# Weights of the closing FFN moved to SyncE's queue, and GpSimd's work in the last loop redistributed

## The chip, the cores and the metric

One core of one Trainium2 chip runs the whole program; the metric is the device time in microseconds (us) of one execution. It is given as the median of three runs, and one more execution was profiled. Engines are named TensorE (PE in the rows, PEld its weight loads), VectorE (DVE), ScalarE (ACT), GpSimd (POOL) and SyncE (SP, whose queue issues most transfers; SPq and ACTq stand for the issuing side of SyncE and ScalarE).

## The reference

The input is an image of 384 x 384 tokens with 128 channels, in float32. Two residual blocks follow each other, cut here to what matters:

```python
# block 1: triangular mixing of the normalised image
xn    = layer_norm(ln_c(x)) * a + b
left  = (xn @ Wl + bl) * sigmoid(xn @ Wlg + blg)
right = (xn @ Wr + br) * sigmoid(xn @ Wrg + brg)
gate  = sigmoid(xn @ Wog + bog)
out   = einsum('bkjd,bkid->bijd', left, right) / 384
x     = x + (layer_norm(out) * gate) @ Wo + bo
# block 2: 64 experts, each picks its 8 tokens of all 147456
t      = ln_t(tokens(x))
probs  = softmax(t @ gate_w.T + gate_b, over tokens)
v, i   = top_k(probs, 8) per expert
pooled = sum over experts' picks of t[i] * v            # (64, 128)
h      = gelu(pooled @ weight1 + bias1)                 # 64 x (128 x 512)
o      = h @ weight2 + bias2                            # 64 x (512 x 128)
x      = tokens(x) + scatter_add(i, o * v)
```

Each expert has its own weights, 16.8 MB for each of the two products of block 2.

## The kernel before, in words

The program has four parts, written out by hand for every engine with semaphores; each engine runs its own list of instructions in order, and loops are real loops on the engines.

**Stage 1** (144 steps of 1024 tokens) normalises, projects and stores left, right and gate to memory. **Stage 2** (128 channels) forms the mixing products on TensorE, stores the result (`mixed_d`), and sums the statistics of its normalisation. Ahead of **stage 3** VectorE splits these statistics into rows (`stat_d`, three stores by SyncE), which `load_parts` brings back step by step (`statrow`).

**Stage 3**, the last loop, has again 144 steps `s` of two halves `h` of 512 tokens. For a step, SyncE loads the mixed values and the gate (`load_mixed`, two transfers of 512 KB), the rows of statistics (`load_parts`, 36 KB) and the input (`load_x3`, 512 KB), and stores the sum (`store_result`, 512 KB); buffers are double, so the load of step s + 2 waits for GpSimd's product of step s (`s_g3`). TensorE's `outer` spreads the rows; VectorE's `weighted` multiplies and adds (L1103); GpSimd's `gate` multiplies by the gate, half by half (L686); TensorE's `project` applies Wo; VectorE's `residual` finishes the first half (L1114); ScalarE's `scale_rest` scales the second (L886), and GpSimd's `residual_rest` adds the input to it (L692, 512 columns). Then the second normalisation: `statistics3` (VectorE, L1123), `moments3` (VectorE, L1132), `scales` (GpSimd's power instruction, L709), `normalise` (ScalarE, L904). TensorE transposes and forms the experts' logits, ScalarE copies between them (`copy_transposed`) and sums exponentials (`exponentials`, L876), whose shift GpSimd's `negate_max` makes (L698); VectorE's `best_values` and `best_places` (L1141, L1147) keep 8 candidates a step, which GpSimd's `keep` copies away each second step (L702, L703).

The helpers `pairs` and `quads` write the first and last steps out and put the rest in a loop. One engine's steps are shifted against another's: while VectorE does the residual of step s, it does the weighted product of s + 1, the statistics of s - 1 and the best values of s - 3.

The first FFN weights (`w1_sb`) fill the `arena`, the large buffer that stages 1 and 2 no longer use in stage 3; its last eighth still holds the loop's sums. So ScalarE's loop is cut into 29 loops with one load of 512 KB between them (`load_w1`, L868), 28 in all, and the last four follow the loop.

**The tail** is a chain: VectorE finds each expert's 8 picks (with one transfer, `pack_hi`, and one, `rowpick`, on the way), GpSimd gathers their rows, they are pooled, and TensorE runs the first FFN product (L1429, 16 groups `j` of 4 experts), Gelu, and the second (L1442). SyncE issues the small transfers of the chain and the loads of the second weights: two groups ahead of the chain's end, the other 14, of 1024 KB, into places of `w1_sb` as the first product releases them (`load_w2`, L566; it counts `s_h1`). GpSimd clears windows for the second product (`win2`), half of them as soon as the first product has finished its first two groups. At the end rows are scattered into the output.

## Time and profile before

| what | value |
|---|---|
| three runs | 2879.32, 2885.48, 2883.23 us; median 2883.23 |
| the profiled execution, its own time | 2879.22 us |
| its span, first to last instruction | 2877.5 us |
| stage 3, by GpSimd's first and last L709 | 1887.2 to 2758.1 us |
| mean granted clock of TensorE | 0.975 of full speed |

The span is what the profile's rows divide; the time of the same execution is 1.7 us longer. In the rows an engine's line is followed by the tile that it writes and those that it reads, with shapes (partitions x columns) and how many instructions are merged into the row. Instructions of one engine overlap by some hundredths of a microsecond, so the start of the next is a better end than start plus length. Brackets say how long the engine was idle ahead of the row, and what ended it.

### The profile page before, as it was taken

The page shows a single profiled execution, that of the slowest core. Times are in us where ns is not written, and L with a number is a line of the kernel's source. Part 1 is how long each engine was busy: PE and PEld are TensorE (multiplying, and loading weights), DVE is VectorE, ACT ScalarE, POOL GpSimd, SP SyncE. Part 2 cuts the span into 40 slices and gives each one's busy share as a digit, 9 for nine tenths or more (in the row PEclk, how much of TensorE's full clock was granted, in tenths as well). Part 3 has the DMA queues.
Part 4 walks back from the last instruction along what each step waited for, and adds up shares of the span by engine and source line. Part 5 has one row for each costly group of instructions (what it writes and reads, how often), then busy time and mean ns, then how long its engine had stood idle before and what let it go on. Part 6 is the DMA issues. An engine that isn't in the chain of part 4 may idle for free.

```text
span 2877.5 us, 65085 instructions
## 1 busy us (share of the span) xinstructions
PE 2605.2 (91%) x14998; PEld 2144.7 (75%) x15070; DVE 2411.0 (84%) x4715; ACT 2254.2 (78%) x4283; POOL 1833.9 (64%) x1920
## 2 busy tenths in 40 slices
PE   7999999999999999999999999589899899988935
PEld 6888888888888887888888888566666666666623
DVE  6777777777777776999999999979899999988962
ACT  6888888888888887787778888568888888888840
POOL 7888888888888887000000000089999999999941
PEclk9999999999999999999999999789999999999978
DMA  5777777777776776999999999699999999999946
GB/s 197 273 270 266 268 273 270 268 265 272 272 269 263 272 272 248 327 332 329 320 324 332 332 331 337 229 336 374 364 365 373 366 373 365 372 355 359 365 147 214
DMA packets 281642, 873.08 MB, mean 303 GB/s; under 512 B 29710, under 2 KB 82080, under 8 KB 281600
## 3 DMA queue, kind: packets, MB, share of 16 engines
q1 hardware_dynamic: 270160, 854.87, 80.6%
q10 hardware_dynamic: 10800, 17.21, 2.0%
q0 software_dynamic: 640, 0.54, 0.2%
q8 instruction: 14, 0.23, 0.0%
q14 instruction: 28, 0.23, 0.0%
HBM read 492.97 MB, written 379.52 MB: 303 GB/s over the span
## 4 chain that ended last, share of the span: by engine, by line
PE 46%; DMA 18%; DVE 9%; issue 9%; POOL 8%; ACT 6%; SPq 3%; DVEq 1%; POOLq 0%; ACTq 0%
PE banks L1307 35%; DMA arena<-left_d 10%; DMA work<-gate_d 5%; PE banks L1296 4%; PE banks L1342 4%; POOL arena L686 3%; POOL arena L692 2%; ACT work L904 2%; PE banks L1393 2%; POOL rs L709 2%; ACT arena L828 2%; DMA work<-in_x_dram 1%; DVE bn L1123 1%; DVE arena L1114 1%; DVE arena L1041 1%
## 5 line engine op out<-in xcount | busy, mean ns | idle before, releaser
L1307 PE MATMUL banks<-x_parts,w_parts 128*128 128x512 f32 x4320 | 1067.4, 398 | 3.4 <-POOL x_parts L624 3.4
L1307 PEld LDWEIGHTS banks<-x_parts,w_parts 128*128 128x128 f32 x4320 | 791.2, 188 | 165.3 <-POOL x_parts L624 3.8
L1342 PE MATMUL banks<-left_parts,right_parts 128*128 128x384 f32 x3456 | 633.2, 342 | 58.4 <-ACT arena L829 51.0
L1342 PEld LDWEIGHTS banks<-left_parts,right_parts 128*128 128x128 f32 x3456 | 608.5, 191 | 82.8 <-issue 79.0
L982 DVE SCALAR_TENSOR_TENSOR arena<-banks,cols,arena 128x512 f32<-128x512 f32 x576 | 406.5, 747 | 247.4 <-ACT arena L794 244.3
L904 ACT ACTIVATE work<-arena,rs 128x128 f32<-128x128 f32 x1152 | 352.6, 388 | 126.6 <-POOL rs L709 126.6
L673 POOL DMA_DIRECT2D coef<-yt x3 | 1.5, 518 | 690.0 <-DVE yt L1033 690.0
L1375 PE MATMUL banks<-wo_sb,arena 128*128 128x128 f32 x2304 | 395.5, 300 | 6.3 <-DVE arena L1114 6.3
L686 POOL TENSOR_TENSOR arena<-arena,work 128x512 f32<-128x512 f32 x288 | 360.4, 1274 | 56.6 <-DVE arena L1103 56.2
L1375 PEld LDWEIGHTS banks<-wo_sb,arena 128*128 128x128 f32 x2304 | 359.9, 192 | 45.6 <-issue 16.7
L624 POOL TENSOR_TENSOR x_parts<-xn,x_parts 128x512 fp32r<-128x512 f32 x288 | 372.1, 1292 | 6.6 <-ACT x_parts L782 6.6
L618 POOL TENSOR_SCALAR arena<-arena,bn,rs 128x128 f32<-128x128 f32 x432 | 365.9, 856 | 0.5 <-POOL rs L611 0.5
L611 POOL TENSOR_TENSOR rs<-vv,mhalf 128x8 f32<-128x8 f32 x144 | 239.1, 1660 | 164.5 <-DVE vv L965 164.5
L800 ACT ACTIVATE arena<-banks,cols 128x512 f32<-128x512 f32 x288 | 198.5, 689 | 180.2 <-PE banks L1307 180.2
L1393 PE MATMUL banks<-yt,gate_t 128*64 128x512 f32 x576 | 214.0, 613 | 77.4 <-ACT yt L895 77.3
L972 DVE TENSOR_SCALAR arena<-arena,bn,rs 128x128 f32<-128x128 f32 x720 | 259.7, 438 | 5.7 <-POOL rs L611 5.4
L1376 PE MATMUL banks<-coef,statrow 128*128 128x128 bf16 x1152 | 253.4, 220 | 0.0
L709 POOL TENSOR_TENSOR rs<-vv,mhalf 128x8 f32<-128x8 f32 x144 | 237.6, 1650 | 6.5 <-DVE vv L1132 3.0
L811 ACT CAST right_parts<-arena 128x1152 fp32r<-128x1152 f32 x128 | 148.6, 1161 | 116.0 <-DMA arena<-right_d 88.4
L1103 DVE SCALAR_TENSOR_TENSOR arena<-work,cols,banks 128x512 f32<-128x512 f32 x288 | 201.0, 739 | 34.7 <-DMA work<-gate_d 19.8
L782 ACT ACTIVATE xn<-banks,cols 128x512 f32<-128x512 f32 x288 | 224.2, 779 | 2.0 <-PE banks L1296 2.0
L782 ACT ACTIVATE x_parts<-banks,cols 128x512 fp32r<-128x512 f32 x288 | 222.6, 773 | 0.0
(180 smaller groups left out, 4180.8 us busy)
## 6 DMA issues: line engine op xcount, KB each, us to landing
arena<-in_x_dram SPq DMA_DIRECT2D x144, 512.0 KB, 3.4
left_d<-arena SPq DMA_DIRECT2D x144, 512.0 KB, 2.6
right_d<-arena SPq DMA_DIRECT2D x144, 512.0 KB, 3.4
gate_d<-arena SPq DMA_DIRECT2D x144, 512.0 KB, 4.2
arena<-right_d SPq DMA_DIRECT2D x128, 576.0 KB, 5.7
arena<-left_d SPq DMA_DIRECT2D x128, 576.0 KB, 6.7
mixed_d<-arena SPq DMA_DIRECT2D x128, 576.0 KB, 4.3
work<-mixed_d SPq DMA_DIRECT2D x144, 512.0 KB, 4.8
```

What stands on the lines that cost most here:

```text
L618: last = nc.gpsimd.tensor_scalar(xhat[:, b, t], xin[:, b, t], mean_of(b, t), rs[:, b, t:t + 1], ALU.subtract, ALU.mult)
L624: nc.gpsimd.tensor_tensor(x_parts[:, LO, b, c], xn[:, b, c], x_parts[:, HI, b, c], ALU.subtract).then_inc(s_lo, 1)
L686: nc.gpsimd.tensor_tensor(gated[:, b, h], gated[:, b, h], gt[:, b, h], ALU.mult).then_inc(s_g3, 1)
L709: nc.gpsimd.tensor_tensor(rs[:, b], vv[:, b], mhalf[:, 0:2 * TILES], ALU.pow).then_inc(s_n3, 1)
L782: last = nc.scalar.activation(dst, ps[c][:, :], ACT.Identity, bias=cols[:, B_COL:B_COL + 1], scale=cols[:, A_COL:A_COL + 1])
L904: last = nc.scalar.activation(ys[:, b, h, c], summed[:, b, h, c], ACT.Copy, scale=rs[:, b, k:k + 1])
L972: last = nc.vector.tensor_scalar(xhat[:, b, t], xin[:, b, t], mean_of(b, t), rs[:, b, t:t + 1], ALU.subtract, ALU.mult)
L982: nc.vector.scalar_tensor_tensor(out=dst[:, b, CHUNK * c:CHUNK * (c + 1)], in0=ps[bank][:, :], scalar=cols[:, col:col + 1], in1=sig[:, c], ...
L1307: last = nc.tensor.matmul(ps[2 + k][:, :], w_parts[:, wq, k], x_parts[:, xq, b, c], start=((wq, xq) == TERMS[0]), stop=((wq, xq) == TERMS[ ...
L1342: last = nc.tensor.matmul(ps[NT * b + t][:, 0:GRID], lr_parts[RIGHT][:, rq, b, k, t * P:(t + 1) * P], lr_parts[LEFT][:, lq, b, k], start=( ...
L1375: nc.tensor.matmul(ps[2 + h][:, tok], gated[:, b, h, tok], wo_sb[:, :], start=True, stop=False)
L1393: nc.tensor.matmul(ps[6 + b][EXPERTS * h:EXPERTS * (h + 1), :], gate_t[:, :], yt[:, b, h], start=True, stop=True).then_inc(s_l3, 1)
```

## The change

1. *SyncE loads all FFN weights.* The cuts in ScalarE's loop go. SyncE issues the first 2 MB of the first weights behind the loads of step 142, the next 12 MB after the last store, the rest when the loop's buffers are free, and behind them the second weights: three groups ahead (the third in `statrow`), the other 13 one by one as `s_h1` counts each group of the first product, which now runs in order. The transfers of the chain (packed candidates, picks, their places) are issued by ScalarE. GpSimd clears the second half of the windows after the whole first product.
2. *GpSimd's step.* `residual_rest` leaves the first 128 of 512 columns to VectorE (`add_rest`, at the end of VectorE's step). `negate_max` goes to ScalarE, at the start of its step. The variances (`moments3`) come from VectorE to GpSimd (`variances`), just ahead of the power instruction.
3. *Rows of statistics* for steps 1 and 2 are loaded after the first of the three stores instead of after the last.
4. ScalarE's loop writes out three pairs of steps ahead instead of two.

The diff, cut to its core (new semaphores and their start values are left out):

```diff
                 s = 2 * i + b
                 sp.wait_ge(s_r3, mark(1, s, 1))
                 sp.wait_ge(s_ra, mark(1, s, 1))
+                sp.wait_ge(s_da, mark(1, s, 1))
                 settle(sp, s_tick_sp)
                 sp.dma_start(out[s], late_arena[:, 1, b].rearrange("p h (c d) -> p (h c) d", c=TILES)).then_inc(s_ost[b], 16)
+
+            w1_view = weight1[:, 0:DIM, :].rearrange("(g j) p n -> j p g n", g=BANDS)
+
+            def load_w1(n):
+                for j in range(2 * n, 2 * n + 2):
+                    sp.dma_start(w1_sb[:, j], w1_view[j]).then_inc(s_w1[n], 16)
...
                         store_result(*halves_of(*shifted4(j, r, -1)))
                     if in_range4(j, r, 1, STEPS):
                         load_x3(*halves_of(*shifted4(j, r, 1)))
+                    if isinstance(j, int) and 4 * j + r == STEPS - 2:
+                        load_w1(0)
 
             load_mixed(0, 0)
             load_mixed(0, 1)
...
-                    load_parts(0, 0)
+                    for r in range(3):
+                        load_parts(0, r)
             sp.wait_ge(s_stst, 16 * NT)
-            for r in range(1, 3):
-                load_parts(0, r)
             quads(sp, STEPS, stage3, drain=1)
 
 
+            for n in range(1, WLOADS - 1):
+                load_w1(n)
+
...
-            load_w2(0)
-            sp.wait_ge(s_pack, 1)
...
-            for n in range(1, WLOADS):
-                sp.wait_ge(s_h1, n + 1)
-                load_w2(n)
+            load_w1(WLOADS - 1)
+            for j in range(SIDE):
+                if j >= W2_EARLY:
+                    sp.wait_ge(s_h1, j - W2_EARLY + 1)
+                load_w2(j)
...
             def residual_rest(i, b):
                 pool.wait_ge(s_x3[b], 16 * (i + 1))
                 pool.wait_ge(s_zr, mark(1, 2 * i + b, 1))
-                half = late_arena[:, 1, b, 1]
-                nc.gpsimd.tensor_tensor(half, half, wv[:, 2, b, 1], ALU.add).then_inc(s_ra, 1)
-
-            def negate_max(i, b):
-                pool.wait_ge(s_e3, mark(1, 2 * i + b - 2, 1))
-                pool.wait_ge(s_m3, mark(2, 2 * i + b, 1))
-                settle(pool, s_tick_pool)
-                nc.gpsimd.tensor_scalar(negmax[:, b], mx[:, b, 0:1], -1.0, 0.0, ALU.mult, ALU.add).then_inc(s_k3, 1)
+                rest = late_arena[:, 1, b, 1, WHOLE * P:]
+                nc.gpsimd.tensor_tensor(rest, rest, wv[:, 2, b, 1, WHOLE * P:], ALU.add).then_inc(s_ra, 1)
 
             def keep(i):
                 pool.wait_ge(s_m3, mark(2, 2 * i + 1, 2))
                 nc.gpsimd.tensor_copy(cand[:, bass.ds(2 * i, 2), :], mx[:, :, :])
                 nc.gpsimd.tensor_copy(cidx[:, bass.ds(2 * i, 2), :], ix[:, :, :]).then_inc(s_q3, 1)
 
+            def variances(i, b):
+                s = 2 * i + b
+                pool.wait_ge(s_bn, mark(1, STEPS + s, 1))
+                pool.wait_ge(s_n3, mark(1, s - 1, 1))
+                settle(pool, s_tick_pool)
+                nc.gpsimd.tensor_scalar(over_tiles(vv[:, b]), bn[:, b, :, :, SQUARES], 1.0 / DIM, EPS,
+                                        ALU.mult, ALU.add).then_inc(s_v3, 1)
+
             def scales(i, b):
                 s = 2 * i + b
                 pool.wait_ge(s_v3, mark(1, s, 1))
                 pool.wait_ge(s_y3, mark(2, s - 2, 2))
+                settle(pool, s_tick_pool)
                 nc.gpsimd.tensor_tensor(rs[:, b], vv[:, b], mhalf[:, 0:2 * TILES], ALU.pow).then_inc(s_n3, 1)
 
             def stage3(i):
...
-                    if in_range(i, b, -4, STEPS):
-                        negate_max(*shifted(i, b, -4))
-                        if b:
-                            keep(i - 2)
+                    if in_range(i, b, -1, STEPS):
+                        variances(*shifted(i, b, -1))
+                    if b and in_range(i, b, -4, STEPS):
...
-            def load_w1(n):
-                j, first = n // 2, BANDS // 2 * (n % 2)
-                some = slice(first, first + BANDS // 2)
-                act.dma_start(w1_sb[:, j, some], w1_view[j, :, some]).then_inc(s_w1, 16)
-
+            def negate_max(i, b):
+                s = 2 * i + b
+                act.wait_ge(s_m3, mark(2, s, 1))
+                act.wait_ge(s_e3, mark(1, s - 1, 1))
+                nc.scalar.activation(negmax[:, b], mx[:, b, 0:1], ACT.Copy, scale=-1.0).then_inc(s_k3, 1)
...
+                    if in_range(i, b, -4, STEPS):
+                        negate_max(*shifted(i, b, -4))
...
-            cuts = [lambda n=n: load_w1(n) for n in range(4 * (WLOADS - 1))]
-            pairs(act, STEPS, stage3, drain=2, cuts=cuts)
...
+            pairs(act, STEPS, stage3, drain=2, lead=3)
...
+            act.wait_ge(s_pack, 1)
+            act.dma_start(pack_hi[:, :], pack[EXPERTS:2 * EXPERTS, :]).then_inc(s_hi, 16)
...
+            act.wait_ge(s_pick, 1)
+            for hh in range(2):
+                for kind in range(2):
+                    act.dma_start(rowpick[EXPERTS * hh:EXPERTS * (hh + 1), kind, :],
+                                 pick[:, kind, hh:TOP:2],
+                                 allow_slow_non_contiguous=True).then_inc(s_rows, 16)
...
+            def add_rest(i, b):
+                dve.wait_ge(s_zr, mark(1, 2 * i + b, 1))
+                some = late_arena[:, 1, b, 1, 0:WHOLE * P]
+                nc.vector.tensor_tensor(some, some, wv[:, 2, b, 1, 0:WHOLE * P], ALU.add).then_inc(s_da, 1)
+
             def statistics3(i, b, h):
                 summed_by = (s_r3, s_ra)[h]
                 dve.wait_ge(summed_by, mark(1, 2 * i + b, 1))
+                if not h:
+                    dve.wait_ge(s_v3, mark(1, 2 * i + b - 2, 1))
+                if h:
+                    dve.wait_ge(s_da, mark(1, 2 * i + b, 1))
+                settle(dve, s_tick_dve)
                 for q in range(TILES // 2):
                     last = nc.vector.bn_stats(six(bn[:, b, TILES // 2 * h + q]), two_tiles(summed[:, b, h, 2 * q:2 * q + 2]))
                 if h:
                     last.then_inc(s_bn, 1)
-
-            def moments3(i, b):
-                s = 2 * i + b
-                dve.wait_ge(s_bn, mark(1, STEPS + s, 1))
-                dve.wait_ge(s_n3, mark(1, s - 2, 1))
-                settle(dve, s_tick_dve)
-                nc.vector.tensor_scalar(over_tiles(vv[:, b]), bn[:, b, :, :, SQUARES], 1.0 / DIM, EPS,
-                                        ALU.mult, ALU.add).then_inc(s_v3, 1)
...
-                        moments3(*shifted(i, b, -1))
...
+                    if in_range(i, b, 0, STEPS):
+                        add_rest(i, b)
...
-            pe.wait_ge(s_w1, 16 * 2 * SIDE)
-
-            order = (WLOADS - 1,) + tuple(range(WLOADS - 1))
-            for n in order:
-                for j in (2 * n, 2 * n + 1):
-                    for g in range(BANDS):
-                        last = nc.tensor.matmul(ps[2][BAND * g:BAND * (g + 1), :], win1[:, g, BAND * j:BAND * (j + 1)],
-                                                w1_sb[:, j, g], start=(j == 2 * order[0]), stop=(j == 2 * order[-1] + 1))
+            for j in range(SIDE):
+                pe.wait_ge(s_w1[j // 2], 32)
+                for g in range(BANDS):
+                    last = nc.tensor.matmul(ps[2][BAND * g:BAND * (g + 1), :], win1[:, g, BAND * j:BAND * (j + 1)],
+                                            w1_sb[:, j, g], start=(j == 0), stop=(j == SIDE - 1))
                 last.then_inc(s_h1, 1)
...
```

In GpSimd's list, in a step written out behind its loop, the order before was this (`rcol` is the scale of the coming step, `arena<-arena,work` the gate product at L686 and the residual at L692, `rs` the power instruction):

```order
L681 COPY rcol<-late 128x8
L686 TENSOR_TENSOR arena<-arena,work 128x512 x2
L698 TENSOR_SCALAR negmax<-mx 128x1
L702 COPY late<-mx 128x16
L703 CAST late<-ix 128x16
L709 TENSOR_TENSOR rs<-vv,mhalf 128x8
L692 TENSOR_TENSOR arena<-arena,work 128x512
```

And after the change, with the variances (`vv`) between the gate products and the power instruction:

```order
L686 COPY rcol<-late 128x8
L691 TENSOR_TENSOR arena<-arena,work 128x512 x2
L709 TENSOR_SCALAR vv<-bn 128x8
L701 COPY late<-mx 128x16
L702 CAST late<-ix 128x16
L717 TENSOR_TENSOR rs<-vv,mhalf 128x8
L697 TENSOR_TENSOR arena<-arena,work 128x384
```

The negation is gone, the variances stand ahead of the two copies, and the residual has 384 columns. VectorE's list, in a step written out behind its loop, before (`banks` are accumulators of TensorE, `bn` the statistics):

```order
L1103 SCALAR_TENSOR_TENSOR arena<-work,cols,banks 128x512 x2
L1123 BN_STATS bn<-arena 128x6 x4
L1132 TENSOR_SCALAR vv<-bn 128x8
L1114 SCALAR_TENSOR_TENSOR arena<-banks,rcol,work 128x128 x4
L1141 MAX mx<-banks 128x8
L1147 MAX_INDEX ix<-mx,banks 128x8
L1103 SCALAR_TENSOR_TENSOR arena<-work,cols,banks 128x512 x2
```

and after:

```order
L1109 SCALAR_TENSOR_TENSOR arena<-work,cols,banks 128x512 x2
L1139 BN_STATS bn<-arena 128x6 x4
L1120 SCALAR_TENSOR_TENSOR arena<-banks,rcol,work 128x128 x4
L1149 MAX mx<-banks 128x8
L1155 MAX_INDEX ix<-mx,banks 128x8
L1128 TENSOR_TENSOR arena<-arena,work 128x128
L1109 SCALAR_TENSOR_TENSOR arena<-work,cols,banks 128x512 x2
```

The variances behind the statistics are gone, and an addition of 128 columns whose two operands (`arena`, `work`) lie in SBUF ends the step, ahead of the next weighted product. SyncE's list behind its loop, before (`arena<-in_L_ffn_weight_dram` of 512 columns are FFN weights):

```order
L521 DMA work<-in_x_dram 128x1024
L528 DMA out_dram<-arena 128x1024 x2
L573 DMA work<-in_L_ffn_weight_dram 16x512 x4
L566 DMA work<-in_L_ffn_weight_dram 128x4x512 x2
L576 DMA pack_hi<-pack 64x17
L580 DMA rowpick<-pick 64x4x1 x4
L583 DMA picks_d<-pick 64x8x1
L586 DMA work<-picks_d 128x512
L588 DMA pick_row<-pick 16x16 x4
L566 DMA arena<-in_L_ffn_weight_dram 128x4x512 x14
```

and after:

```order
L529 DMA work<-in_x_dram 128x1024
L543 DMA arena<-in_L_ffn_weight_dram 128x4x512 x2
L537 DMA out_dram<-arena 128x1024 x2
L543 DMA arena<-in_L_ffn_weight_dram 128x4x512 x12
L591 DMA work<-in_L_ffn_weight_dram 16x512 x4
L543 DMA arena<-in_L_ffn_weight_dram 128x4x512 x2
L583 DMA work<-in_L_ffn_weight_dram 128x4x512 x2
L583 DMA statrow<-in_L_ffn_weight_dram 128x4x512
L583 DMA arena<-in_L_ffn_weight_dram 128x4x512 x13
```

Weights now follow the stores at once, and no small transfer of the selection stands between them.

## Rows read from the trace of the kernel before

**Rows 1.** The page: its first line.
```profile
span 2877.5 us, 65085 instructions
```

**Rows 2.** Table by stage: stretch, length, busy time of each engine, clock, DMA, GB/s.
```profile
2100.00:2300.00 200.00, 181.85 (x1232) 132.35 (x1247) 182.35 (x460) 169.11 (x527) 189.69 (x233) 1.00 0.98 368
...
2160.00:2178.00 18.00, 17.05 (x116) 12.35 (x117) 16.94 (x45) 15.73 (x50) 17.62 (x23) 1.00 1.02 401
```

**Rows 3.** Groups by line, 1900 to 2740: busy, mean ns, idle before.
```profile
L709 POOL TENSOR_TENSOR rs<-vv,mhalf 128x8 f32<-128x8 f32 x138 | 227.6, 1650 | 3.4
```

**Rows 4.** Timeline of GpSimd, quiet stretch: start, length, instruction, idle before.
```profile
2148.01 1.65 POOL L709 TENSOR_TENSOR rs<-vv,mhalf 128x8 f32<-128x8 f32 x1
2149.63 1.27 POOL L692 TENSOR_TENSOR arena<-arena,work 128x512 f32<-128x512 f32 x1
2150.84 0.19 POOL L681 COPY rcol<-late 128x8 f32 x1
2151.20 2.50 POOL L686 TENSOR_TENSOR arena<-arena,work 128x512 f32<-128x512 f32 x2 [0.17 <-DVE arena L1103]
2153.67 0.19 POOL L698 TENSOR_SCALAR negmax<-mx 128x1 f32<-128x1 f32 x1
...
2154.09 1.65 POOL L709 TENSOR_TENSOR rs<-vv,mhalf 128x8 f32<-128x8 f32 x1
```

**Rows 5.** Timeline of VectorE in the same stretch.
```profile
2150.39 1.39 DVE L1103 SCALAR_TENSOR_TENSOR arena<-work,cols,banks 128x512 f32<-128x512 f32 x2
2151.69 1.43 DVE L1123 BATCH_NORM_STATS2 bn<-arena 128x6 f32<-128x256 f32 x4
2153.30 0.43 DVE L1132 TENSOR_SCALAR vv<-bn 128x8 f32<-128x8 f32 x1 [0.18 <-DVE bn L1123]
```

**Rows 6.** Timeline around a weight load: GpSimd's power instructions, ScalarE's issue.
```profile
2092.86 1.64 POOL L709 TENSOR_TENSOR rs<-vv,mhalf 128x8 f32<-128x8 f32 x1
...
2094.89 0.39 ACTq L868 DMA_DIRECT2D arena<-in_L_ffn_weight_dram  x1
...
2098.55 1.65 POOL L709 TENSOR_TENSOR rs<-vv,mhalf 128x8 f32<-128x8 f32 x1
...
2105.33 1.65 POOL L709 TENSOR_TENSOR rs<-vv,mhalf 128x8 f32<-128x8 f32 x1
```

**Rows 7.** Waits of GpSimd, 1900 to 2740: us in total, times, longest.
```profile
POOL arena L686 <- DVE arena L1103: 42.1, 94, 1.4
```

**Rows 8.** Timeline of GpSimd at the program's start.
```profile
9.89 3.21 POOL L618 TENSOR_SCALAR arena<-arena,bn,rs 128x128 f32<-128x128 f32 x3 [0.26 <-POOL rs L611]
```

**Rows 9.** One line of the first stage: shortest, median, longest in ns.
```profile
L965 DVE TENSOR_SCALAR vv<-bn x144: 170/172/174, 7.6 to 1119.3; 128x8 f32<-128x8 f32 x144
```

**Rows 10.** Timeline just ahead of the last loop: VectorE and GpSimd.
```profile
1860.23 0.56 DVE L1068 TENSOR_TENSOR arena<-arena 128x384 f32<-128x384 f32 x1
...
1860.40 0.44 POOL L681 COPY rcol<-late 128x8 f32<-128x8 f32 x1 [17.58 <-ACT late L850]
```

**Rows 11.** DMA issues, 1900 to 2750: count, size, median us to landing.
```profile
arena<-in_L_ffn_weight_dram ACTq DMA_DIRECT2D x28, 512.0 KB, 8.2
```

**Rows 12.** Timeline at the loop's start: SyncE's row loads, VectorE's second product.
```profile
1873.27 2.39 SPq L518 DMA_DIRECT2D statrow<-stat_d  x3
...
1876.67 1.41 DVE L1103 SCALAR_TENSOR_TENSOR arena<-work,cols,banks 128x512 f32<-128x512 f32 x2 [5.24 <-issue]
```

**Rows 13.** Timeline of the tail, with one step of the chain (picks).
```profile
2751.41 4.97 SPq L528 DMA_DIRECT2D out_dram<-arena  x2
...
2797.26 1.86 DMA rowpick<-pick
...
2816.14 16.09 PE L1429 MATMUL banks<-arena,yt 128*32 128x512 f32 x128 [0.36 <-DVE yt L1247]
...
2822.00 29.95 SPq L566 DMA_DIRECT2D arena<-in_L_ffn_weight_dram  x14
...
2863.79 0.65 PE L1442 MATMUL banks<-arena 128*32 128x128 f32 x16 [1.90 <-DMA arena<-in_L_ffn_weight_dram]
```

More of the change, by code:

```diff
@@ L36 @@
 CENTRED = 5
+WHOLE = 1
 TOP = 8
@@ L217, in build, with w2_place @@
         statrow = sb("statrow", [P, 4, 2, CHUNK], BF16)
+        W2_EARLY = 3
+        w2_in_rows = statrow[:, :, :, :].rearrange("p r h n -> p (r h n)").bitcast(FP32).rearrange("p (g c n) -> p g c n", g=BANDS, c=HC)
+        def w2_place(j):
+            return w2_in_work[:, j] if j < 2 else w2_in_rows if j < W2_EARLY else w2_in_w1[:, j - W2_EARLY]
         CANDS = STEPS * TOP
@@ L387, in build @@
         s_ra = sem("s_ra")
+        s_da = sem("s_da")
         s_v3 = sem("s_v3")
@@ L398, in build @@
         s_ost = [sem(f"s_ost{b}") for b in range(2)]
-        s_w1 = sem("s_w1")
-        s_w2 = [sem(f"s_w2{n}") for n in range(WLOADS)]
+        s_w1 = [sem(f"s_w1{n}") for n in range(WLOADS)]
+        s_w2 = [sem(f"s_w2{j}") for j in range(SIDE)]
         s_b1 = sem("s_b1")
@@ L1422, in _ @@
             pe.wait_ge(s_pl, 1)
[L1423 to L1430 removed]
+            for j in range(SIDE):
+                pe.wait_ge(s_w1[j // 2], 32)
+                for g in range(BANDS):
+                    last = nc.tensor.matmul(ps[2][BAND * g:BAND * (g + 1), :], win1[:, g, BAND * j:BAND * (j + 1)],
+                                            w1_sb[:, j, g], start=(j == 0), stop=(j == SIDE - 1))
                 last.then_inc(s_h1, 1)
@@ L1435, in _ @@
             pe.wait_ge(s_win, HC)
-            for n in range(WLOADS):
-                pe.wait_ge(s_w2[n], 32)
-                for j in (2 * n, 2 * n + 1):
-                    w2 = w2_in_work[:, j] if n == 0 else w2_in_w1[:, j - 2]
-                    for c in range(HC):
-                        for g in range(BANDS):
-                            last = nc.tensor.matmul(ps[1][BAND * g:BAND * (g + 1), 0:DIM], win2[c][:, g, BAND * j:BAND * (j + 1)],
-                                                    w2[:, g, c], start=(j == 0 and c == 0), stop=(j == SIDE - 1 and c == HC - 1))
+            for j in range(SIDE):
+                pe.wait_ge(s_w2[j], 16)
+                w2 = w2_place(j)
+                for c in range(HC):
+                    for g in range(BANDS):
+                        last = nc.tensor.matmul(ps[1][BAND * g:BAND * (g + 1), 0:DIM], win2[c][:, g, BAND * j:BAND * (j + 1)],
+                                                w2[:, g, c], start=(j == 0 and c == 0), stop=(j == SIDE - 1 and c == HC - 1))
             last.then_inc(s_h2, 1)
```

47 lines of the change are left out of this document (12 added, 35 removed).

## The prediction

> **What bounds the kernel now.** I read the page first, then the table by stage, then the last loop line by line. The profiled execution has a span of 2877.5 us [rows 1] and a time of its own of 2879.22 us, 4.0 us below the median of the three runs (2883.23 us). The change touches the last loop (about 1887 to 2748 us) and what lies on both sides of it, so those parts alone are worked out. In the loop TensorE, VectorE and GpSimd are each busy for over nine tenths, and the transfers for 0.98 of the time at 368 GB/s [rows 2]: everything is close to its limit, and an edit is worth only what the next limit leaves of it.
>
> The step time is counted by GpSimd's power instruction (L709), which comes once a step: 138 of them in 840 us, so **6.09 us a step** [rows 3]. A quiet stretch shows what paces it. GpSimd's L709 starts at 2148.01 and again at 2154.09, 6.08 us with all rows between them nearly touching [rows 4]; every second step has no copies to keep (L702, L703) and takes 5.69, as from 2092.86 to 2098.55 [rows 6]. A quiet pair is 11.77 us, 5.89 a step. VectorE runs without a real gap beside it [rows 5]. So GpSimd and VectorE pace the quiet loop together. The other 0.2 us a step comes after ScalarE has issued one of its 28 loads of first FFN weights: behind the one at 2094.89 the next step takes 6.78 us [rows 6]. What grows there is GpSimd's wait for VectorE's weighted product, which has itself waited for its loads: 42.1 us over the loop, 94 times, 1.4 us at the longest [rows 7].
>
> **The change, part by part.** *GpSimd's step.* Before, from the starts in [rows 4]: power 1.62, residual 1.21, copy 0.15 (the row shows 0.36, of which 0.17 is a wait), two gate products 2.47, the negation with what follows 0.42 where two copies stand in it, else 0.24 (what the sum leaves of the 5.69 of [rows 6]). The residual shrinks from 512 columns to 384. Between the 8-column copy at 0.19 us and the 512-column addition at 1.27 [rows 4] a column costs 2.1 ns, so 128 of them are 0.27 us and the residual falls to about 0.94. The negation (0.19) leaves for ScalarE, busy for 0.85 of the loop [rows 2] and so with 0.9 us a step to spare. In its place come the variances, 0.20 us for so small a tile, and the power behind them must now wait for GpSimd's own result: at the start of the program the same pair of engine and wait cost 0.26 us, the idle time of L618 [rows 8]. That is 0.46, and the two copies hide in it. Sum: 1.62 + 0.94 + 0.15 + 2.47 + 0.46 = 5.64 us.
>
> *VectorE's step* loses the variances. They cost it more than their work: L1132 takes 0.43 us where the like instruction of the first stage took 0.17 [rows 5, 9], and it ends when the gate products end (2153.73 and 2153.70 us [rows 4, 5]). It was held up by GpSimd's instruction. Without it the residual follows the statistics, whose last ends at 2153.12, so about 0.6 us of 5.89 goes, and an addition of 128 columns comes: 0.56 us for 384 columns [rows 10] makes that 0.2 to 0.3. VectorE then needs about 5.5 us, less than GpSimd.
>
> *The price of that addition.* It reads two operands in SBUF while GpSimd works. The loop of before has no such instruction, but the rows just ahead of it do: L1068, an addition of VectorE from 1860.23 to 1860.79, overlaps GpSimd's L681 from 1860.40, and that copy ends at 1860.84 after 0.44 us instead of 0.19 [rows 4, 10]. So one holds the other. VectorE reaches the addition 5.2 to 5.3 us after the start of its weighted product (its whole step of before, 5.89, less the 0.6), when GpSimd is in the power instruction: the gate products start 0.81 us after the weighted one [rows 4, 5], so by the sums above power lies 3.7 to 5.4 us after it. It waits for the end of it and runs ahead of the residual. The Trainium skill (SBUF — State Buffer, Who interferes with whom) says that a VectorE instruction with two SBUF inputs and a GpSimd instruction that reads SBUF lock each other out for a whole instruction; the two overlaps agree, and by a reading without the lock the sum below would be 21 us lower. GpSimd pays between 0.03 us (what the held-up L1132 overhung) and 0.25 (the copy's delay). I take the middle, 0.15: 5.79 us a step. With 0.03 left for odd waits the loop runs at **5.82**.
>
> *Weights out of the loop.* 28 x 512 KB leave it [rows 11]. What remains are four transfers of as much a step (mixed, gate, input, output) and a small one, 2.1 MB, at 5.82 us some 365 GB/s: the rate of today, and below the 401 that a stretch of 18 us held [rows 2]. So the loop's loads should be on time and the 0.2 us a step of [rows 6] goes. Together 6.09 - 5.82 = 0.27 us over 140 steps: **-38 us**. Bounds: 5.64 a step (no price for the addition, -63) and 6.02 (the price 0.25 and half of today's 0.2 of late loads, -10).
>
> *Start of the loop.* The rows of statistics for steps 1 and 2 were issued after the third store had landed, from 1873.27; VectorE's second product, behind TensorE's on those rows, starts at 1876.67 after 5.24 us of idle time [rows 12]. Loaded earlier, it can follow some 4.6 us sooner. But the mixed loads of step 2 stand behind SyncE's wait for the last store, which stays: they go out after one load of rows instead of three, 1.6 us sooner. **-2 us**, between -1.6 and -4.6.
>
> *Tail.* The second FFN product ends on its loads: 14 of 1024 KB, issued from 2822.00, 5.9 us into the first product (2816.14), the last in at 2863.79 [rows 13]. Now three are loaded ahead instead of two, and the fourth may go when the first of 16 groups of the first product is done, about 1.5 us into it (before, four groups were waited for, 5.9 us). A load of 1024 KB at the 401 GB/s of [rows 2] is 2.6 us, so 41.8 us for 14 become 39.2 for 13, and the last is in 40.7 us after the start of the first product, not 47.7: -7.0. GpSimd's clearing of the second half of the windows moves behind the first product and is covered by those loads. Against it: 12 of the first weights' loads, 2.6 us each, now run from the last store (in the row from 2751.41 to 2756.38) to about 2790, and five more loads to about 2805, beside the selection chain. They are in before the first product needs them at 2816. But the transfers of the packed candidates, of the picks (at 2797.26, 1.86 us [rows 13]) and the gather of rows stand on that chain, the first two now from ScalarE, and share the engines with them. A 512 KB load of ScalarE landed after 8.2 us in the loop [rows 11]; that small ones pay for such company no run here shows. Bounds: nothing, and the end of the stream with one load more (picks in by 2807 instead of 2799, +8). I take +5, since three are on the path. **-2 us**, from -7 to +1; the extra pair unrolled ahead of ScalarE's loop executes the same steps and costs nothing.
>
> Sum: 2879.2 - 38 - 2 - 2 = 2837, and with the 4.0 of the median **2841 us**.
>
> **Rivals.**
> 1. *The addition costs nothing.* It finds GpSimd between instructions, 5.67 a step: 0.15 x 140 = 21 us less, **2820**. Against it speaks that GpSimd is hardly ever between two [rows 4].
> 2. *Slower: VectorE comes to the addition late.* If GpSimd has begun its residual by then, the addition waits for its end (0.94), the weighted product starts after it, and the gate product must wait for the first half of that (the 0.81 of [rows 4, 5]): GpSimd idles for about 0.8, 6.44 a step, and the next step begins with the same phase. 0.62 x 140 = 87 us more, **2928**. It decides at 5.4 us after the weighted product's start, and I put VectorE 0.1 to 0.2 ahead of that; once ahead, the phase gives it 0.4 us of slack. Each late load can tip a step over, so some steps will be like this.
> 3. *Transfers bind.* They were busy 0.98 at 368 GB/s [rows 2]. If that is all that the loop's mixture carries, 2.13 MB need 5.80, and some of today's waits for late loads stay: 5.95, 18 us more, **2859**. The Trainium skill (DMA: Bandwidth & Descriptors, Specifications) gives a limit of about 358 GB/s of memory for a core; by an estimate from that page the step would be 5.96 us and the time 2861. The 401 GB/s of [rows 2] speaks against it.
> 4. *No gain in the loop*: GpSimd's relief goes into waits for TensorE, busy 0.91 of the loop [rows 2], and the step stays near 6.07. **2877**, with a tail that gives back its gain 2881.
>
> **How the numbers follow.** Chances: the forecast (2825 to 2855) 0.50, the first rival 0.15, the second 0.10, the third 0.16, the fourth 0.09. A measurement of this kernel tells 0.2% (6 us) from no change. Faster: 0.50 + 0.15 + 0.16 and a part of the fourth, 0.83; same 0.06; slower 0.11. The range goes from 2808 (5.64 a step with the better ends of start and tail) to 2873 (6.02 with the worse), and leaves out the second rival and most of the fourth.
>
> **What the profile after would show.** Power instructions 5.7 to 5.9 us apart all through the loop, without the slow pairs; VectorE's new addition lasting well over 0.3 us on average and ending with the power instruction; GpSimd's residual near 0.94 us; ScalarE without a wait for a negation. Transfers of first weights after the last store, the second product's last load about 41 us after the start of the first, and the picks in some us later. An addition that ends with the residual instead, and gate products that wait 0.8 us, would be the second rival; gate loads of 8 us and more the third; a first product that waits for weights would make the tail's term wrong.

## The result, and the profile after

The changed kernel takes **2870.75 us** (median of 5 runs, 2868.96 to 2871.71) where the kernel before took 2885.48 in the same comparison (5 runs, 2879.32 to 2890.04): a ratio put at 0.9963, 95% interval 0.9946 to 0.998. It is faster, by 15 us between the medians and 11 by the ratio (6 to 16 by its interval), where 42 were forecast: a quarter to a third. The number lies inside the range given (2808 to 2873), at its upper end, and that is luck: of the 38 us that the loop was to give, none came.

The two profiled executions, cut at the same places:

| part | before, us | after, us | difference |
|---|---|---|---|
| up to the first weighted product (1870.0, 1863.3) | 1870.0 | 1863.3 | -6.7 |
| from there to the first power instruction | 17.2 | 12.9 | -4.3 |
| loop, 143 steps between power instructions | 871.0 | 873.0 | +2.0 |
| from the last power instruction to the end | 119.3 | 120.8 | +1.5 |

Hardly anything of the change lies in the first part, and in the profiles of the runs below it ends anywhere from 1863 to 1879 us, so those 6.7 us say nothing. The other three parts add up to -0.8 us. The execution profiled before was as fast as the fastest of its five runs (2879.22 us), the one profiled after the slowest of its five (2871.71), so these two profiles do not show where the 11 to 15 us lie. What failed is the loop: it was to be 38 us shorter. The rows that answer to [rows 2, 3], the first from the list of one line's instructions (count, shortest/median/longest ns, first and last start), the second from the table by stage:

```profile
L717 POOL TENSOR_TENSOR rs<-vv,mhalf x144: 1638/1648/1796, 1876.2 to 2749.2; 128x8 f32<-128x8 f32 x144
```
```profile
2100.00:2300.00 200.00, 181.06 (x1242) 131.93 (x1241) 179.04 (x459) 169.74 (x557) 182.36 (x228) 1.00 0.96 348
```

873.0 / 143 = 6.105 us a step, against 6.091 before. GpSimd is busy for less (182 of 200 us instead of 190), the transfers run at 348 GB/s instead of 368, and no weight loads stand between the steps any more. Instead the steps alternate: 5.70, 6.45, 5.70, 6.45, in 132 of the 143. A timeline of two of them, cut to the rows that matter:

```profile
2214.34 1.65 POOL L717 TENSOR_TENSOR rs<-vv,mhalf 128x8 f32<-128x8 f32 x1 [0.28 <-POOL vv L709]
...
2215.87 0.27 DVE L1128 TENSOR_TENSOR arena<-arena,work 128x128 f32<-128x128 f32 x1
...
2215.95 1.05 POOL L697 TENSOR_TENSOR arena<-arena,work 128x384 f32<-128x384 f32 x1
...
2216.12 2.44 ACT L900 ACTIVATE work<-arena,rs 128x128 f32<-128x128 f32 x8 [1.36 <-POOL rs L717]
...
2218.47 1.04 ACT L891 COPY yt<-banks 128x512 f32<-128x512 f32 x2
...
2219.18 1.46 PE L1402 MATMUL banks<-yt,gate_t 128*64 128x512 f32 x4 [1.03 <-ACT yt L891]
...
2220.04 1.65 POOL L717 TENSOR_TENSOR rs<-vv,mhalf 128x8 f32<-128x8 f32 x1
...
2220.88 0.70 DVE L1149 MAX8 mx<-banks 128x8 f32<-128x512 f32 x1 [0.95 <-PE banks L1402]
...
2221.66 1.00 POOL L697 TENSOR_TENSOR arena<-arena,work 128x384 f32<-128x384 f32 x1
...
2222.42 0.39 DVE L1128 TENSOR_TENSOR arena<-arena,work 128x128 f32<-128x128 f32 x1
2222.73 1.39 DVE L1109 SCALAR_TENSOR_TENSOR arena<-work,cols,banks 128x512 f32<-128x512 f32 x2
2223.55 2.51 POOL L691 TENSOR_TENSOR arena<-arena,work 128x512 f32<-128x512 f32 x2 [0.69 <-DVE arena L1109]
...
2226.02 0.20 POOL L709 TENSOR_SCALAR vv<-bn 128x8 f32<-128x8 f32 x1
...
2226.50 1.65 POOL L717 TENSOR_TENSOR rs<-vv,mhalf 128x8 f32<-128x8 f32 x1 [0.28 <-POOL vv L709]
```

Read along the brackets this is one chain. The power instruction that ends at 2215.99 releases ScalarE's normalisation (L900); behind it on ScalarE stand the copies (L891); TensorE's logits (L1402) wait 1.03 us for them; VectorE's best values (L1149) wait 0.95 for the logits; then come places, addition (L1128) and weighted product (L1109), for which GpSimd's gate product (L691) waits 0.69, the variances, and the power instruction that ends at 2228.15. That is 12.16 us, and between the two power instructions there is one more: the chain takes two steps, **6.08 us each**, whatever GpSimd's own sum is. In the long step the addition also starts inside GpSimd's residual (2221.66 to 2222.66) and lasts 0.39 us instead of 0.27. The waits over the loop, VectorE's and GpSimd's (us in total, times, longest):

```profile
DVE mx L1149 <- PE banks L1402: 60.9, 65, 1.0
```
```profile
POOL arena L691 <- DVE arena L1109: 52.0, 75, 1.0
```

The same chain stands in the kernel before, between the rows of [rows 4, 5]:

```profile
2149.78 2.45 ACT L904 ACTIVATE work<-arena,rs 128x128 f32<-128x128 f32 x8 [0.68 <-POOL rs L709]
...
2152.14 1.04 ACT L895 COPY yt<-banks 128x512 f32<-128x512 f32 x2
2152.85 1.46 PE L1393 MATMUL banks<-yt,gate_t 128*64 128x512 f32 x4 [0.26 <-ACT yt L895]
...
2154.68 0.68 DVE L1141 MAX8 mx<-banks 128x8 f32<-128x512 f32 x1
```

After the change the best values start 0.24 us behind the end of the logits' row (2220.88 and 2219.18 + 1.46). Here they could have started at 2152.85 + 1.46 + 0.24 = 2154.55 and did at 2154.68: **0.13 us of slack**, and no wait in the row that would tell of it. Over the loop (1900 to 2720) the best values never start less than 0.33 us behind the logits, so the chain itself made none of them wait. So the chain was 11.77 - 0.13 = 11.64 us for two steps, or up to 0.07 less: at 2157.07 the gate product starts 0.15 us behind the half of the weighted product that it needs, where 0.08 is the least over the loop. The change adds to it the addition (0.31 from 2222.42 to 2222.73) and, between gate product and power instruction, 0.48 instead of 0.24: 12.12 to 12.19, and 12.16 is measured. That VectorE lost its variances could bring 0.13 us at the most.

### The profile page after: what moved, and what is told of

Its sections match the earlier page's. It is cut to its first block and busy times, and to the rows that moved or that the text cites. A ratio compares the mean times of both kernels' runs of the same rounds, so it can differ in the third digit from the quotient of the medians.

```text
span 2870.0 us, 65801 instructions
## 1 busy us (share of the span) xinstructions
PE 2596.8 (90%) x15070; PEld 2136.9 (74%) x15070; DVE 2395.0 (83%) x4715; ACT 2263.0 (79%) x4427; POOL 1806.9 (63%) x1920
## 5 line engine op out<-in xcount | busy, mean ns | idle before, releaser
L1351 PE MATMUL banks<-left_parts,right_parts 128*128 128x384 f32 x3456 | 624.9, 339 | 58.5 <-ACT arena L837 50.8
L1351 PEld LDWEIGHTS banks<-left_parts,right_parts 128*128 128x128 f32 x3456 | 599.7, 189 | 83.5 <-issue 80.3
L900 ACT ACTIVATE work<-arena,rs 128x128 f32<-128x128 f32 x1152 | 352.5, 388 | 136.5 <-POOL rs L717 136.5
L691 POOL TENSOR_TENSOR arena<-arena,work 128x512 f32<-128x512 f32 x288 | 360.1, 1271 | 64.7 <-DVE arena L1109 64.7
L1402 PE MATMUL banks<-yt,gate_t 128*64 128x512 f32 x576 | 214.5, 615 | 87.2 <-ACT yt L891 84.2
L968 DVE BATCH_NORM_STATS2 bn<-arena 128x6 f32<-128x256 f32 x576 | 207.4, 421 | 6.3 <-DMA arena<-in_x_dram 6.3
```

The source lines that it names most:

```text
L691: nc.gpsimd.tensor_tensor(gated[:, b, h], gated[:, b, h], gt[:, b, h], ALU.mult).then_inc(s_g3, 1)
L900: last = nc.scalar.activation(ys[:, b, h, c], summed[:, b, h, c], ACT.Copy, scale=rs[:, b, k:k + 1])
L1351: last = nc.tensor.matmul(ps[NT * b + t][:, 0:GRID], lr_parts[RIGHT][:, rq, b, k, t * P:(t + 1) * P], lr_parts[LEFT][:, lq, b, k], start=( ...
```

## The experiments

Three theories: the **chain** through the logits; the **lock**, by which VectorE's addition and a GpSimd instruction that reads SBUF hold each other up; and the **transfers**. Each kernel is timed against the kernel before on the same chip. That kernel's own median was 2887 us beside e1 to e4, 2878 beside e5 to e8 and 2888 beside e9 to e12, so rows of different groups compare by their ratios, not by their medians. "Step" is the profiled execution's mean distance of power instructions.

| kernel | median us | ratio to before (95%) | step |
|---|---|---|---|
| changed kernel | 2870.75 | 0.9963 (0.9946 to 0.998) | 6.105 |
| e1 copies first | 2871.13 | 0.994 (0.9919 to 0.996) | 6.065 |
| e2 no addition | 2856.74 | 0.9899 (0.985 to 0.9947) | 5.966 |
| e3 addition from the accumulator | 2875.51 | 0.9945 (0.9923 to 0.9967) | 6.046 |
| e4 weights only | 2854.64 | 0.988 (0.9834 to 0.9926) | 5.957 |
| e5 = e1 and e3 | 2843.75 | 0.9857 (0.9821 to 0.9893) | 5.939 |
| e6 = e5, addition early | 2845.14 | 0.9882 (0.9849 to 0.9915) | 5.879 |
| e7 = e1 and e2 | 2851.48 | 0.9908 (0.9872 to 0.9945) | 5.928 |
| e8 weights after the picks | 2876.80 | 0.9989 (0.9969 to 1.0009) | 6.094 |
| e9 = e6, half of the input | 2828.85 | 0.9806 (0.9777 to 0.9835) | 5.720 |
| e10 = e1, addition early | 2840.23 | 0.9833 (0.9807 to 0.9859) | 5.844 |
| e11 steps only | 2893.34 | 1.002 (1.0003 to 1.0037) | 6.163 |
| e12 = e3, addition early | 2860.32 | 0.9908 (0.9885 to 0.9931) | 5.966 |

**e1, copies first.** ScalarE's order within a step:

```diff
-                        normalise(*shifted(i, b, -1))
-                    if in_range(i, b, -2, STEPS):
                         copy_transposed(*shifted(i, b, -2))
+                    if in_range(i, b, -1, STEPS):
+                        normalise(*shifted(i, b, -1))
```

> ScalarE copies the transposed values (L891) before it normalises (L900), the rest as in the changed kernel. Chain theory: in the changed kernel the power instruction releases the normalisation, behind it on ScalarE stand the copies, and on these the logits, VectorE's best values and places, its addition, the weighted product, the gate product, the variances and the next power instruction but one: 12.15 us for two steps. With the copies first that chain is gone and GpSimd's own 5.70 us a step is the bound: loop 143 x 0.40 = 57 us shorter, about 2815. Lock theory: the addition still falls into GpSimd's residual in every second step, 6.08 a step, about 2871. Transfer theory: 5.95 a step, about 2849.

Measured: 6.065 a step, and a ratio whose interval overlaps that of the changed kernel; the chain theory as I had put it, as the only cause, fell. The timeline shows why:

```profile
2211.01 0.70 DVE L1149 MAX8 mx<-banks 128x8 f32<-128x512 f32 x1 [0.38 <-POOL late L702]
...
2212.32 1.00 POOL L697 TENSOR_TENSOR arena<-arena,work 128x384 f32<-128x384 f32 x1
...
2212.54 0.92 DVE L1128 TENSOR_TENSOR arena<-arena,work 128x128 f32<-128x128 f32 x1
...
2213.39 1.39 DVE L1109 SCALAR_TENSOR_TENSOR arena<-work,cols,banks 128x512 f32<-128x512 f32 x2
2214.20 1.28 POOL L691 TENSOR_TENSOR arena<-arena,work 128x512 f32<-128x512 f32 x1 [0.69 <-DVE arena L1109]
```

The wait for the logits is gone. In its place the best values wait 0.38 us for GpSimd's copies (L702), the addition starts 0.22 us into GpSimd's residual and lasts 0.92 instead of 0.27, and the gate product waits 0.69 as before.

**e2, no addition.** `add_rest` goes, with `WHOLE = 0` for GpSimd's residual.

> VectorE's addition goes, GpSimd's residual has all 512 columns again, the rest as in the changed kernel. Chain theory: the chain of two steps loses the 0.31 us from the addition to the weighted product, 11.84 or 5.92 a step, and GpSimd's own step is 5.70 + 0.26 = 5.96; the longer counts: 143 x 0.14 = 20 us shorter, about 2851. Lock theory: 5.96 too, about 2850, so this run separates these two only from a view in which the addition costs nothing: that one has 6.1 or more, 2871 or more.

Measured: 5.966, most steps 5.92. Giving GpSimd back 128 columns of work makes the loop 20 us shorter and the kernel faster (ratios 0.9899 and 0.9963): the addition costs more than it saves where it stands. The chain without it and GpSimd's own sum would both give 5.92 here, so this run does not tell which of them sets the step.

**e3, addition from the accumulator.**

```diff
-                nc.vector.tensor_tensor(some, some, wv[:, 2, b, 1, 0:WHOLE * P], ALU.add).then_inc(s_da, 1)
+                    last = nc.vector.scalar_tensor_tensor(out=summed[:, b, 1, c], in0=ps[3][:, c * P:(c + 1) * P],
+                                                          scalar=rcol[:, b, TILES + c:TILES + c + 1], in1=xs[:, b, 1, c],
...
-                for c in range(TILES):
+                for c in range(WHOLE, TILES):
```

> VectorE makes the same 128 columns at the same place, from TensorE's accumulator and the input in one instruction, as in the first half, and ScalarE scales three tiles instead of four. It then reads one operand in SBUF instead of two. Chain theory: the instruction is as long as before (0.28 to 0.34 us) and stands in the same chain, so 6.1 a step, 2868 to 2878. Lock theory: nothing holds it up any longer in GpSimd's residual, GpSimd runs at 5.70 to 5.80 a step: 2815 to 2830.

Measured: 6.046, as the chain theory has it; without the lock alone a step is only 0.06 us shorter. The edit also makes GpSimd's copy of the scales wait for the addition (26.2 us over the loop), but behind that copy the gate product still waits for the weighted product (21.2 us), so it is not the copy that sets the step.

**e4, weights only.** The functions of a step as in the kernel before, all else as in the changed kernel.

> The work of the steps as in the kernel before (residual of 512 columns, negation on GpSimd, variances on VectorE); the weights on SyncE's queue, the early rows and the rest as in the changed kernel. If the weight loads in the loop made the slow steps of the kernel before: 5.89 a step throughout, 143 x 0.215 = 31 us below the changed kernel, about 2840. If the transfers of a step bind whatever else goes: 5.95 to 6.05, 2849 to 2863. If the slow steps had another cause: 6.09, 2871.

Measured: 5.957, the lower end of what the transfers would give and above the 5.89 of weight loads as the only cause: steps of 5.69 stand beside steps of 6.1 to 6.7. Without the loads in the loop 871.0 us become 851.9, 19 us; adding the redistribution gives 21 back.

**e5, copies first and addition from the accumulator.**

> The copies first and the addition from the accumulator together. Theory of two causes: in every second step the addition came late, in one kernel because the best values waited for the logits, in the other because it fell into GpSimd's residual and was held; each alone gives 6.45 us in every second step, so undoing one leaves the step as it was, and undoing both frees GpSimd's own 5.70 us: 5.70 to 5.85 a step, 2812 to 2835. Rival: the best values now wait for GpSimd's two copies (0.4 us in every second step with the copies first), and this keeps 6.0 a step: about 2856. Transfer theory: 5.95 a step, about 2849.

Measured: 5.939, and a ratio of 0.9857, clear of both e1 and e3. Two edits of which neither gains alone gain together, so in the changed kernel either of two causes is enough to keep the step long. The size was too hopeful, 5.939 for 5.70 to 5.85: steps of 5.66 lie between steps with waits for gate loads (25.6 us over the loop, 2.1 in the changed kernel).

**e6, addition early.** In e5, `add_rest` between `residual` and `best_values`.

> As the one before, with the addition between VectorE's residual and its best values instead of behind its best places. Theory of two causes: GpSimd's 5.70 us stays the bound, 2812 to 2835, as there; the addition is out of the way between the places and the weighted product, so never later. Rival of GpSimd's two copies: while the best values wait for them 0.4 us, the addition of 0.3 us fills the wait, so this one is 0.15 us a step, 20 us, faster than the one before. If the addition waits for ScalarE's scaling there, it is slower than the one before.

Measured: 5.879 in the profile and no difference in time from e5 (the intervals overlap), above the 2812 to 2835 expected; GpSimd's copies are not what is left.

**e7, copies first and no addition.**

> The copies first and no addition, GpSimd's residual with 512 columns. Theory of two causes: neither is left, GpSimd's own step is 5.92 to 5.96 and binds: 2845 to 2852; the steps of 6.2 to 6.5 that the kernel without the addition still has go, if they come from the logits. Transfer theory: the same 5.95, but with waits for the gate's loads.

Measured: 5.928 (5.92 to 5.94 in eight of ten steps); the steps of 6.2 to 6.5 of e2 are nearly gone. GpSimd's own sum binds here.

**e8, weights after the picks.**

```diff
+            sp.wait_ge(s_rows, 16 * 4)
             load_w1(WLOADS - 1)
```

> The changed kernel, but SyncE issues the last 2 MB of the first weights and the three early groups of the second only when the picks have landed. If the stream of weights makes the small transfers of the chain slow (the transfer of the candidates 5.72 us instead of 1.76, that of the picks 5.72 instead of 1.86), the picks take about 1.9 us again and the candidates stay at 5.7: 4 us less behind the loop, about 2867. If ScalarE's queue makes them slow, both stay: 2871.

The chain that ended last, behind the loop, first of the changed kernel, then of e8 (start, us, what):

```profile
2780.43 5.72 DMA pack_hi<-pack
...
2793.62 5.72 DMA rowpick<-pick
...
2804.53 4.06 DMA work<-out_dram,rowidx
...
2815.02 15.90 PE banks L1435 x128
...
2842.91 14.20 DMA arena<-in_L_ffn_weight_dram
2857.16 1.12 PE banks L1447 x32
```
```profile
2787.94 5.53 DMA pack_hi<-pack
...
2800.94 1.88 DMA rowpick<-pick
...
2808.02 11.33 DMA work<-out_dram,rowidx
```

The picks take 1.88 us when the stream stands still, so it is the stream and not ScalarE's queue. But the weights held back then run beside the gather, 11.33 us instead of 4.06, and the whole is not faster: 2876.80 and a ratio of 0.9989, where about 2867 was expected.

**e9, half of the input.** e6 with

```diff
+                some = slice(0, 2 * TILES if isinstance(i, int) and i < 2 else TILES)
```

as the part of the input that is loaded.

> The kernel with the copies first and the early addition from the accumulator, but from the fifth step on the load of the input brings half of its bytes (256 KB; the second half of the tokens keeps old values, so this kernel leaves part of the input out). If the transfers set what is left above GpSimd's 5.66 us (the steps of 5.8 to 6.9 behind late gate loads), the step falls to 5.66 to 5.70 throughout: 143 x 0.2 = 29 us less, 2808 to 2820. If something else sets them, the step stays near 5.88: 2838 to 2846.

Measured: 5.720. Table by stage, e6 and then e9 (columns as in [rows 2]):

```profile
2100.00:2300.00 200.00, 179.42 (x1276) 128.62 (x1292) 185.08 (x477) 171.61 (x544) 188.35 (x239) 1.00 0.98 361
```
```profile
2100.00:2300.00 200.00, 185.35 (x1325) 131.70 (x1322) 188.45 (x488) 175.92 (x557) 192.32 (x244) 1.00 0.92 325
```

With an eighth of a step's bytes gone, 0.16 of the 0.22 us above 5.66 go, a little less than expected (2828.85 for 2808 to 2820): with the chain and the lock away, late loads make most of what is left above GpSimd's sum.

**e10, copies first and the changed kernel's own addition early.**

> As the kernel with the copies first and the early addition, but the addition is again the one of the changed kernel, with both operands in SBUF. Lock theory: it falls beside GpSimd's variances, copies and power instruction; where power has begun, the addition lasts over 1 us and ends with it, and the best values, the weighted and the gate product come as much later: 5.95 to 6.4 a step, 2850 to 2910. If operands in SBUF cost nothing: the same 5.88, 2838 to 2846.

Measured: 5.844 and the best ratio of the kernels that do the whole work, 0.9833 (the intervals of e5 and e6 overlap it). The lock theory's forecast fell: the additions take 0.27 to 0.33 us. One of them, beside a power instruction that has begun:

```profile
1898.07 1.65 POOL L717 TENSOR_TENSOR rs<-vv,mhalf 128x8 f32<-128x8 f32 x1 [0.21 <-POOL vv L709]
...
1899.18 0.29 DVE L1128 TENSOR_TENSOR arena<-arena,work 128x128 f32<-128x128 f32 x1 [0.78 <-ACT arena L882]
```

The other way round the lock does show. Here the power instruction begins while an addition runs, and lasts 1.78 us instead of 1.65:

```profile
2131.03 0.28 DVE L1128 TENSOR_TENSOR arena<-arena,work 128x128 f32<-128x128 f32 x1
2131.05 1.78 POOL L717 TENSOR_TENSOR rs<-vv,mhalf 128x8 f32<-128x8 f32 x1 [0.27 <-POOL vv L709]
```

So it was in 73 of the 122 steps of e10 in which the addition was first: the power instruction took up to 1.79 us and ended 1.51 to 1.54 us behind the addition. Over all steps that is 0.03 us a step.

**e11, steps only.** The kernel before with the redistribution and nothing else.

> The kernel before with the work of the steps redistributed as in the changed kernel (addition of 128 columns on VectorE, negation on ScalarE, variances on GpSimd), and nothing else: weights in ScalarE's loop, rows late, tail as before. Theory of two causes: every second step 6.45 as in the changed kernel, 6.08 on average, and part of the late loads on top: 6.1 to 6.25 a step, 2880 to 2902, not faster than the kernel before. If the redistribution relieves GpSimd as the forecast had it: 5.82 + 0.2 of late loads, 2868 or less.

Measured: 6.163 with the alternation of 5.70 and 6.45, ratio 1.002 (1.0003 to 1.0037): not faster, as the theory of two causes has it. With e4 every combination of the two parts is measured: weights alone -19 us in the loop, redistribution alone +10, both together +2. The parts do not add up: with the redistribution in place, taking the weights out gives 8 us instead of 19.

**e12, addition from the accumulator and early, ScalarE's order left.**

> The changed kernel with the addition made from the accumulator and put between VectorE's residual and its best values; ScalarE's order as in the changed kernel, copies behind the normalisation. The lock is gone, and the chain through the logits is shorter by the addition's 0.3 us: 12.15 - 0.3 = 11.85 for two steps, 5.92 a step, and no less: 2842 to 2852. If the length of that chain does not set the step, it goes to the 5.88 of the kernel with the copies first, with steps of 5.66 wherever the loads are on time.

```profile
2232.12 1.65 POOL L718 TENSOR_TENSOR rs<-vv,mhalf 128x8 f32<-128x8 f32 x1
...
2238.31 1.65 POOL L718 TENSOR_TENSOR rs<-vv,mhalf 128x8 f32<-128x8 f32 x1 [0.27 <-POOL vv L710]
...
2243.97 1.65 POOL L718 TENSOR_TENSOR rs<-vv,mhalf 128x8 f32<-128x8 f32 x1
```

Two steps are 11.85 us, the figure expected from the chain without the addition. The mean, 5.966, is 0.04 above it and the time 8 us above the expected upper end, with late loads on top. It is e6 with the chain left in: 5.966 against 5.879. The times of these two do not separate them (their intervals overlap), but e10, timed beside e12, is clear of it.

## Why the prediction was wrong

**The step that failed** is the one in the first part, "So GpSimd and VectorE pace the quiet loop together", and the loop's term built on it, 5.64 + 0.15, "5.82". Both engines looked full, so I took the longer of their sums. The third path, power instruction, normalisation, copies, logits, best values, weighted product, gate product, had 0.13 us of slack in 11.77, and I did not follow it from one power instruction to the next but one. The change lengthened it by 0.55, of which e12 tests the addition's 0.31 (without it two steps take 11.85 instead of 12.16); the 0.24 of the variances is read from the rows alone. The loop stayed at 6.105 a step instead of 5.82. The chain is enough for that without the lock (e3, 6.046), and the lock without the chain (e1, 6.065), so a second step failed beside it: that the addition "waits for the end of it and runs ahead of the residual". With both out of the way (e5, e6, e10) steps of 5.66 appear, near the 5.64 of the sum.

**GpSimd's sum** was right as a sum: 5.66 to 5.70 wherever nothing waits, the residual 1.00 to 1.07 instead of 0.94.

**The price of the addition**: the mechanism was half right. I had it wait for the power instruction; it does not. In the changed kernel 69 additions began in the last 0.2 us of a power instruction and took 0.270 to 0.274 us; the 21 of e10 that began earlier in one took 0.28 to 0.30 and ended up to 1.5 us before it did. 71 began during GpSimd's residual, and every one ended 0.145 to 0.152 us after that residual. What GpSimd was to pay, 0.15 a step, it did not pay in its own instructions; it paid by waiting for the weighted product behind a late addition, 0.69 us in a long step. The Trainium skill (SBUF — State Buffer, Who interferes with whom) has the lock for GpSimd instructions that read SBUF. This trace agrees for the residual of 384 columns, and e10 for a power instruction that begins during an addition; neither agrees for an addition that begins during a power instruction, which reads 8 columns. The measurement decides. Of the two overlaps that the prediction called on, only L1068 is an addition of two operands in SBUF; L1132 (`vv<-bn`) reads one tile, so it was no instance of it.

**The second rival** came true in every second step: 6.45 where 6.44 was worked out. It had the place and the price, but not the cause. VectorE is not late by its own work; it waits 0.95 us for the logits, and only then falls into the residual (in e1 it waits 0.38 for GpSimd's copies instead). I had put it 0.1 to 0.2 ahead and expected it to stay away once ahead.

**The fourth rival**, no gain in the loop and a step near 6.07, came nearest in size (6.105). It looked for the waits at TensorE, and there they are, but not because TensorE is full: its logits themselves wait 1.03 us for ScalarE's copies.

**The weights** were mis-sized: 0.2 us a step forecast, 0.134 measured (e4), 19 us. **Transfers**, the third rival, set almost no step of the changed kernel (0.96 busy at 348 GB/s, 2.1 us of waits for gate loads over the loop), but do so next: with the chain and the lock away VectorE waits 22.5 to 28.2 us for them (e10, e5, e6), and the step is 5.84 to 5.94. So "the loop's loads should be on time" would have failed too at the pace forecast, and e9 shows that fewer bytes help. The Trainium skill (DMA: Bandwidth & Descriptors, Specifications) gives about 358 GB/s for a core; e10 moved 368 over the same 200 us, so no wall at 358 shows here.

**Start**: -4.3, the better end of -1.6 to -4.6, as the second product now follows the first at once. From the first weighted product to the first power instruction the runs with the early rows take 12.5 to 14.7 us, the two without them 17.2 and 17.4. First the row before, then two after ([rows 12] has the second product of before):

```profile
1870.02 1.40 DVE L1103 SCALAR_TENSOR_TENSOR arena<-work,cols,banks 128x512 f32<-128x512 f32 x2 [0.15 <-DVE arena L1069]
```
```profile
1863.32 1.41 DVE L1109 SCALAR_TENSOR_TENSOR arena<-work,cols,banks 128x512 f32<-128x512 f32 x2 [0.15 <-DVE arena L1075]
...
1864.89 1.41 DVE L1109 SCALAR_TENSOR_TENSOR arena<-work,cols,banks 128x512 f32<-128x512 f32 x2 [0.17 <-issue]
```

**Tail**: +1.5, where -2 stood with +1 as its end. Candidates and picks cost 4.0 and 3.9 us more and the gather 1.3 less, 6.5 together where +5 stood; the second weights' last load is in 42.1 us after the first product's start instead of 47.7, -5.5 (-7.0 forecast), and 0.9 less follow it. The rest, 1.4, comes from the loop's end to the selection, for which the forecast had no term.

## What to carry to other kernels

An engine that is nearly full need not be the bound: follow the chain that carries a loop over, from one instruction to itself in a later step, through every engine's fixed order, and compare its length for each step with the engines' sums. Slack on it shows no wait; it is found by adding the usual hand-over time to the end of what is waited for. Where a helper engine takes over work, put it where that engine waits or has slack, not at the end of its step in front of the instruction that others wait for: the same addition, moved ahead of the best values and with the copies ahead of the normalisation (e10), made this kernel 1.7% faster than the one before instead of 0.4%.

## What was not expected of the hardware

- An addition of 128 columns with both operands in SBUF is held by GpSimd's addition of 384 columns until 0.15 us after its end (71 of 71), and not by a power instruction of GpSimd, 1.65 us on 8 columns, that has begun before it (90 of 90 took 0.27 to 0.30). A power instruction that begins during the addition is held: it took up to 1.79 us (e10).
- GpSimd's second instruction waits 0.28 us when it needs the result of the one just before it (67 times in the loop; 0.20 us of copies hide in it in every second step).
- A transfer of a few KB beside a stream of 1024 KB loads takes 5.5 to 5.7 us instead of 1.8 to 1.9. The gather took 11.3 us beside it (e8) and 4.1 when it was over (changed kernel).
